# Attention with relative positions and a mixture of experts on one core: heads in pairs on two row halves, and the order of the work around them

## The chip, the cores and the metric

The kernel is one launch on one core of a Trainium2 chip. The metric is the device time of that launch in microseconds. TensorE is called PE here, VectorE DVE, ScalarE ACT, GpSimd POOL, and SyncE, which issues most DMAs, SP.

## The reference

`x` is 8 batches of 512 tokens of width 128. A layer norm, scaled and shifted per batch, feeds an attention of 16 heads of width 8 with relative positions; the result is gated per batch, added to `x`, normalised again and sent through a shared feed-forward block and two of eight experts per token.

```python
scores = einsum(Q, K) * scale                         # 512 x 512 per head
c2p = take_along_axis(einsum(Q, pos_key) * scale, clip(k - q + 64, 0, 127))
p2c = take_along_axis(einsum(K, pos_query) * scale, clip(q - k + 64, 0, 127)).swapaxes(-1, -2)
probs = softmax(scores + c2p + p2c)
ctx = probs @ V;  x = x + ga * (ctx @ Wo.T + bo)
x = x + gb * (shared(h) + sum over 2 of 8 experts (h))
```

There are 8 x 16 = 128 heads of 512 x 512 scores. Outside a band of 128 positions the two position terms are constant along a row or a column; inside the band each row is shifted by one against the row before it.

## The kernel before

**Heads and slots.** Every engine's program runs the same loop of slots, `slot(u)`, u from -16 on; slot u holds the four 128-row score tiles of head u in two halves of two tiles. Position h of a slot is u mod 16, and 16 slots are one batch. An engine works its list strictly in order and waits on counting semaphores.

**Rows.** q and k (f32) are split by POOL into three bf16 parts each (`split_qk`), written to DRAM (`write_parts`) and read back as stacks of 48 rows per head (`stack`, six DMAs for a group of four heads, `q_rows` and `k_rows`, L387 to L406), so that one bf16 product with six part pairs gives nearly f32 accuracy. Rows 64 to 72 hold the constants beyond the band (`end_rows`, `split_ends`, `write_ends`) and ones set once in setup (`fix_q_rows`, `fix_k_rows`).

**Windows.** Per head and side, `raw(u, k)` (L568) multiplies rows of q or k with a table of position differences: four products of 48 rows and 128 columns into PSUM bank 6, side 0 in half 0, side 1 in half 1. `make_skewed` (DVE, L1183) adds the step mask that POOL made (`step_mask`, L1006) and writes `stage`; SP writes it to DRAM with a row pitch of 256 floats (`write_skewed`, L372) and reads it back with a pitch of 255 (`load_skewed`, L361 and L362), which shifts each row. Query windows (`winc`) are added by DVE, key windows (`winp`) are transposed by PE into the score tile. Raw products run `LEAD` = 4 heads ahead of the scores, window loads two.

**Scores.** `scores(u, i)` (L584) makes two bf16 products of 73 rows into one of the PSUM banks 0 to 2 and adds two transposed key windows; in tiles 0 and 3 one of them has 64 rows only (L597, L601). DVE forms the negated sum with the query windows and its row minimum (`score_min`, L1194), ACT the exponential (L876). One slot later PE transposes the probabilities (L612) into banks 3 and 4, ACT copies them to `pT` (L870), and `times_v` (through the helper at L511) multiplies a group of four heads with v, each in 32 of the 128 columns of PE, in positions 1 and 2 modulo 4. `copy_pv` and `turn_context` follow.

**Work of the next and of the last batch** is spread over the positions: for the next batch row normalising (POOL, L998, position 0), hT (1), q and k (2), `split_qk` (3), end rows (4), step columns (5), `split_ends` (6), values (8), `parts_to_dram` (8); for the last batch the output projection (5), row statistics (6, ACT with two table loads in 7), `h2_rows` (8), router logits (12), `choose` (13), `places` (14) and `to_experts`, eight scatters by POOL (15). Banks 7 and, before the loop, others serve these products in the order that `aux_order` lists.

**After the loop** come the shared block, then 39 tiles of 256 rows by expert, then the sums. They are not touched.

## Time and profile before

| | |
|---|---|
| three runs | 1235.44, 1217.38, 1228.59 us; median 1228.59 |
| profiled execution | 1220.55 us, span 1218.7 us |
| mean granted TensorE clock | 0.947 of 2.4 GHz |
| busy: PE, DVE, ACT, POOL | 1095.7, 750.2, 740.0, 610.7 us |
| DMA | 303.14 MB, 249 GB/s over the span |

PE is busy in nine tenths of the span. A busy PE is not PE at its peak: products are pipelined, and the starts of successive ones say more than their lengths.

### The profile page before, as it was taken

The page shows a single profiled execution, that of the slowest core. Times are in us where ns is not written, and L with a number is a line of the kernel's source. Part 1 is how long each engine was busy: PE and PEld are TensorE (multiplying, and loading weights), DVE is VectorE, ACT ScalarE, POOL GpSimd, SP SyncE. Part 2 cuts the span into 40 slices and gives each one's busy share as a digit, 9 for nine tenths or more (in the row PEclk, how much of TensorE's full clock was granted, in tenths as well). Part 3 has the DMA queues.
Part 4 walks back from the last instruction along what each step waited for, and adds up shares of the span by engine and source line. Part 5 has one row for each costly group of instructions (what it writes and reads, how often), then busy time and mean ns, then how long its engine had stood idle before and what let it go on. Part 6 is the DMA issues. An engine that isn't in the chain of part 4 may idle for free.

```text
span 1218.7 us, 25043 instructions
## 1 busy us (share of the span) xinstructions
PE 1095.7 (90%) x8215; PEld 788.9 (65%) x8215; DVE 750.2 (62%) x2101; ACT 740.0 (61%) x1312; POOL 610.7 (50%) x583
## 2 busy tenths in 40 slices
PE   4299999999999999999899899999999988999980
PEld 3176667665666666676667666666666557999980
DVE  7676567685657665766767576667655463333336
ACT  2377677876766676668667777777777511333330
POOL 5355246547534863675376558626242221444445
PEclk8589999998989999999999999999989999999995
DMA  9899998998898999998998999999976352666646
GB/s 254 206 304 269 307 304 248 287 311 253 238 301 248 284 264 302 279 261 264 320 292 245 291 292 282 264 310 277 306 236 173 84 157 60 201 207 207 202 149 211
DMA packets 372044, 303.14 MB, mean 249 GB/s; under 512 B 26845, under 2 KB 360222, under 8 KB 371774
## 3 DMA queue, kind: packets, MB, share of 16 engines
q1 hardware_dynamic: 360896, 288.00, 82.2%
q0 software_dynamic: 4544, 9.38, 2.1%
q10 hardware_dynamic: 6478, 4.17, 1.2%
q8 instruction: 68, 1.11, 0.4%
q14 instruction: 58, 0.48, 0.1%
HBM read 202.56 MB, written 100.92 MB: 249 GB/s over the span
## 4 chain that ended last, share of the span: by engine, by line
PE 64%; DVE 11%; DMA 8%; SPq 5%; issue 4%; ACT 4%; POOL 3%; DVEq 0%; POOLq 0%
PE ps L511 39%; PE ps L612 13%; PE ps L514 9%; DMA winp<-skewed 6%; DVE score L1194 2%; POOL expert_rows L1049 2%; ACT pT L870 1%; DVE stage L1183 1%; ACT score L876 1%; DMA pT<-expert_rows 1%; POOL x_pair L998 1%; ACT L901 1%; ACT L899 1%; SPq L372 1%; PE ps L787 1%
## 5 line engine op out<-in xcount | busy, mean ns | idle before, releaser
L1006 POOL TENSOR_TENSOR mask_t<-mask_sb,D_sb 128x512 f32<-128x512 f32 x256 | 265.6, 1048 | 355.9 <-DVE stage L1183 355.8
L1194 DVE CUSTOM_DVE_ANT_0 score<-ps,winc 128x512 f32<-128x512 f32 x512 | 332.8, 686 | 127.8 <-PE ps L514 122.7
L870 ACT ACTIVATE pT<-ps 128x512 f32<-128x512 f32 x512 | 278.7, 595 | 208.1 <-PE ps L612 201.6
L876 ACT ACTIVATE score<-score,low 128x512 f32<-128x512 f32 x512 | 341.5, 720 | 16.4 <-DVE low L1194 16.1
L612 PE MATMUL ps<-id_sb,score 128*128 128x128 f32 x2048 | 281.3, 282 | 9.9 <-ACT pT L870 9.9
L612 PEld LDWEIGHTS ps<-id_sb,score 128*128 128x128 f32 x2048 | 231.9, 144 | 21.0 <-issue 10.4
L514 PE MATMUL ps<-id_sb,winp 128*128 128x128 f32 (+1 forms) x1024 | 235.8, 288 | 0.0
L1183 DVE TENSOR_TENSOR stage<-ps,mask_t 128x512 f32<-128x512 f32 x256 | 176.0, 688 | 77.8 <-PE ps L511 64.1
L511 PE MATMUL ps<-k_rows,q_rows 73*128 73x320 bf16 (+3 forms) x1024 | 202.4, 279 | 16.0 <-DMA winp<-skewed 15.7
L514 PEld LDWEIGHTS ps<-id_sb,winp 128*128 128x128 f32 (+1 forms) x1024 | 137.5, 142 | 70.7 <-issue 29.6
L511 PE MATMUL ps<-pT 128*128 128x128 f32 (+1 forms) x940 | 160.9, 328 | 6.9 <-DMA pT<-in_wpq 6.1
L511 PEld LDWEIGHTS ps<-pT 128*128 128x128 f32 x940 | 145.0, 191 | 19.1 <-DMA pT<-in_wpq 6.1
L511 PEld LDWEIGHTS ps<-k_rows,q_rows 73*128 73x128 bf16 x1024 | 87.9, 106 | 96.0 <-issue 63.3
L1078 POOL DMA_INDIRECT token_rows<-pT,to_u x78 | 74.7, 957 | 120.0 <-ACT pT L971 69.8
L511 PE MATMUL ps<-pT,v_sb 128*32 128x512 f32 x1024 | 129.3, 625 | 0.7 <-ACT pT L870 0.7
L1049 POOL DMA_INDIRECT expert_rows<-rows,idx_u x64 | 62.6, 979 | 67.3 <-DVE idx_u L1274 49.2
L963 ACT ACTIVATE pT<-ps 128x512 f32<-128x512 f32 x39 | 23.3, 599 | 95.7 <-PE ps L511 95.7
L511 PE MATMUL ps<-table,k_rows 48*128 48x128 bf16 x512 | 51.8, 223 | 17.4 <-DVE stage L1183 17.3
L511 PE MATMUL ps<-table,q_rows 48*128 48x128 bf16 x512 | 52.4, 225 | 13.7 <-DMA k_rows<-end_parts 10.8
L511 PEld LDWEIGHTS ps<-pT,v_sb 128*32 128x32 f32 x1024 | 27.6, 111 | 49.2 <-issue 42.2
L511 PEld LDWEIGHTS ps<-table,k_rows 48*128 48x128 bf16 x512 | 29.8, 96 | 43.4 <-issue 43.3
L511 PEld LDWEIGHTS ps<-table,q_rows 48*128 48x128 bf16 x512 | 29.7, 96 | 38.4 <-issue 36.0
(197 smaller groups left out, 989.3 us busy)
## 6 DMA issues: line engine op xcount, KB each, us to landing
skewed<-stage SPq DMA_DIRECT2D x256, 256.0 KB, 4.1
winc<-skewed SPq DMA_DIRECT2D x128, 512.0 KB, 5.3
winp<-skewed SPq DMA_DIRECT2D x128, 512.0 KB, 6.5
pT<-in_w_cat SPq DMA_DIRECT2D x39, 576.0 KB, 4.0
k_rows<-parts SPq DMA_DIRECT2D x64, 168.0 KB
q_rows<-parts SPq DMA_DIRECT2D x32, 192.0 KB
parts<-part SPq DMA_DIRECT2D x14, 384.0 KB
pT<-expert_rows SPq DMA_DIRECT2D x39, 130.0 KB, 2.2
```

What stands on the lines that cost most here:

```text
L372: sp.dma_start(dst, stage[:, u % 2, NB * k:NB * (k + 1), :]).then_inc(w_out[u % 2], 16)
L511: return pe.matmul(o, l, r_, start=start, stop=stop)
L514: return pe.matmul(o, src, ident_, start=start, stop=stop, is_transpose=True)
L612: last = pe.transpose(ps[:, PT_BANK + o % 2, j * P:(j + 1) * P], score[:, o % NS, j * P:(j + 1) * P], id_sb[:, :])
L870: act.activation(pT[:, u % NPT, :, i * P:(i + 1) * P], ps[:, PT_BANK + o % 2, :].rearrange("p (n q) -> p n q", n=NB), ACT.Copy).then_inc(p ...
L876: act.activation(score[:, o % NS, :], score[:, o % NS, :], ACT.Exp, scale=-1.0, bias=low[:, o % NS:o % NS + 1]).then_inc(exps, 1)
L963: act.activation(sil_t[t % 2][:, 0:2 * TR], ps[:, b0, :], ACT.Silu)
L1006: pool.tensor_tensor(mask_t[:, 2 * (u % 2) + k, :, :], mask_sb[:, :].unsqueeze(1).to_broadcast([P, NB, P]), D_sb[:, n % 2, k, :, h].unsque ...
L1049: pool.indirect_dma_start(slots_dram, bass.IndirectOffsetOnAxis(idx_u[:, k, t:t + 1], 0), rows2[:, k, t, :], None).then_inc(scattered, 16)
L1078: pool.indirect_dma_start(back_dram, bass.IndirectOffsetOnAxis(to_u[t % 4][:, s:s + 1], 0), yr[t % 3][:, s, :], None).then_inc(y_back[t % ...
L1183: dve.tensor_tensor(stage[:, u % 2, NB * k:NB * (k + 1), :], ps[:, RAW, :].rearrange("p (n s) -> p n s", n=NB), mask_t[:, 2 * (u % 2) + k, ...
L1194: dve.tensor_tensor_reduce(score[:, o % NS, :], ps[:, S_BANK + o % 3, :], winc[:, w0:w0 + T], -1.0, 3.0e38, ALU.add, ALU.min, low[:, o % N ...
```

## The change

- Heads go in pairs. Rows are 64 per head, two heads fill 128 partitions of `q_rows` and `k_rows`; end rows and constants have fixed places among the 64. The layout of the rows is made in DRAM (`qk_img`, one image for q, two for k; `tab_img` for the tables), whose constant rows are written once in setup by ACT's queue; `stack` has three DMAs.
- A slot now has tiles 2(u mod 2) and one more of both heads of a pair; `base_pair` makes their bf16 products, alternating between the heads, `turn_windows` adds the key windows of each; the 64-row transposes become products over 128 rows with 64 columns of the identity.
- `raw_pair` makes both heads' raw products of one side once per slot, behind the probability transposes of half 0, three pairs ahead. Score and raw tiles share banks 0, 1, 2 and 6 in a fixed order (`RING_SEQ`). `make_skewed` follows both heads' score passes in half 0.
- In DRAM a row of the skewed buffer holds its four blocks side by side (4 KB pitch), key windows are read as one run of 4 KB per partition; six slots in DRAM instead of four, four window slots in SBUF instead of three. SP loads a pair at a time, key side first; stage writes come late in the slot, `parts_to_dram` and `stack` behind them.
- The next batch's work comes two positions earlier (`PREP`); `split_qk` is spread over three positions, `to_experts` over two, `h2_rows` over two; POOL makes the masks first in each slot. `residual` moves from position 1 to 5.
- Setup: `fix_q_rows` and `fix_k_rows` go; images of constants are written instead, and the gaps of six skewed slots are cleared instead of four.

```diff
-LEAD = 4
+NPAIR = NH // 2
+PLEAD = 3
+PREP = 2
 RING = 3
+RPAIRS = RING * QG // 2
 KW = T - SPAN
 WIN = 256
 WT = 576
 WSLOT = 3 * WT + WIN
-NW = 3
-SK = 4
+NW = 4
+SK = 6
 NS = 8
 NPT = 6
 SEL = 32
@@ -42,9 +45,10 @@
 PARTS = (2, 0), (1, 0), (0, 0), (0, 1), (0, 2), (1, 1)
...
+HROWS = 64
+ROW_STEP = HROWS // D
+Q_END_ROWS = (6, 7, 14), (15, 22, 23)
+K_END_ROWS = 30, 31, 38
 
 RW = C + 2
...
+RING_BANKS = 0, 1, 2, 6
...
+def ring_order():
+    seq = []
+    for u in range(-H, NH + H):
+        for half in range(2):
+            k, i = u // 2, 2 * (u % 2) + half
+            if 0 <= k < NPAIR:
+                seq += [("s", score_count(2 * k + a, i)) for a in range(2)]
+            if half == 0 and 0 <= k + PLEAD < NPAIR:
+                seq += [("r", raw_count(2 * (k + PLEAD) + a, u % 2)) for a in range(2)]
+    return seq
+
+
+RING_SEQ = ring_order()
+RING_AT = {item: i for i, item in enumerate(RING_SEQ)}
+
+
+def ring_bank(kind, count):
+    return RING_BANKS[RING_AT[kind, count] % 4]
...
+        def write_k_parts(eng, i):
+            j, step, count = ROWS_OF_PART[1][i]
+            for img in (1, 2):
+                dst = bass.AP(qk_img.tensor, img * IMG + j * T, [[ROW_STEP * T, P], [step * T, count], [1, T]])
+                eng.dma_start(dst, part[i][:, 1, :].unsqueeze(1).to_broadcast([P, count, T])).then_inc(parts_out, 16)
...
+            def skew_at(u, side):
+                return ((u % SK) * 2 + side) * P * NB * WIN + P
+
+            def load_query_side(u):
+                sp.wait_ge(w_out[0][u % 2], slot_count(u, 2))
                 if u >= NW:
-                    sp.wait_ge(scored, 4 * (u - NW) + 4)
-                    sp.wait_ge(s_ps, 4 * (u - NW) + 4)
+                    sp.wait_ge(scored, score_count(u - NW, NB - 1) + 1)
                 else:
                     sp.wait_ge(zero_set, 2)
-                src = (u % SK) * 8 * P * WIN + P
                 dst = bass.AP(winc, (u % NW) * WSLOT, [[NW * WSLOT, P], [WT, NB], [1, WIN]])
-                sp.dma_start(dst, bass.AP(skew_dram, src, [[WIN - 1, P], [P * WIN, NB], [1, WIN]])).then_inc(c_in[u % NW], 16)
-                sp.dma_start(winp[:, u % NW, :, :], bass.AP(skew_dram, src + NB * P * WIN, [[WIN - 1, P], [P * WIN, NB], [1, WIN]])).then_inc(p_in[u % NW], 16)
-
-            def write_skewed(u, k):
-                sp.wait_ge(m_done, 2 * u + k + 1)
+                src = bass.AP(skew_dram, skew_at(u, 0), [[NB * WIN - 1, P], [WIN, NB], [1, WIN]])
+                sp.dma_start(dst, src).then_inc(c_in[u % NW], 16)
+
+            def load_key_side(u):
+                sp.wait_ge(w_out[1][u % 2], slot_count(u, 2))
+                if u >= NW:
+                    sp.wait_ge(s_ps, score_count(u - NW, NB - 1) + 1)
+                else:
+                    sp.wait_ge(zero_set, 2)
+                src = bass.AP(skew_dram, skew_at(u, 1), [[NB * WIN - 1, P], [1, NB * WIN]])
+                sp.dma_start(winp[:, u % NW, :, :].rearrange("p n w -> p (n w)"), src).then_inc(p_in[u % NW], 16)
+
+            def write_skewed(u, side):
+                sp.wait_ge(m_done, raw_count(u, side) + 1)
                 if u >= SK:
                     v = u - SK
-                    sp.wait_ge((c_in, p_in)[k][v % NW], slot_count(v, NW))
+                    sp.wait_ge((c_in, p_in)[side][v % NW], slot_count(v, NW))
                 else:
                     sp.wait_ge(gaps_zeroed, 16 * (SK + 1))
-                dst = bass.AP(skew_dram, ((u % SK) * 8 + NB * k) * P * WIN + P, [[WIN, P], [P * WIN, NB], [1, P]])
-                sp.dma_start(dst, stage[:, u % 2, NB * k:NB * (k + 1), :]).then_inc(w_out[u % 2], 16)
+                dst = bass.AP(skew_dram, skew_at(u, side), [[NB * WIN, P], [WIN, NB], [1, P]])
+                sp.dma_start(dst, stage[:, u % 2, NB * side:NB * (side + 1), :]).then_inc(w_out[side][u % 2], 16)
...
             def stack(g):
-                n, r0, h0 = g // QG, ring(QG * g), QG * (g % QG)
+                n, h0 = g // QG, QG * (g % QG)
+                g0 = 2 * (g % RING)
                 sp.wait_ge(parts_out, 16 * N_PARTS * (n + 1))
                 if g >= RING:
                     sp.wait_ge(s_ps, 16 * (g - RING) + 16)
-                else:
-                    sp.wait_ge(q_fixed, g + 1)
-                    sp.wait_ge(k_fixed, 2 * g + 2)
                 done = stacked[g % RING]
-                sp.dma_start(q_rows[0:QK_ROWS, r0:r0 + QG, :], parts_dram[0, h0:h0 + QG, :, :].rearrange("h r t -> r h t")).then_inc(done, 16)
+                sp.dma_start(q_rows[:, g0:g0 + 2, :], qk_img[0, h0:h0 + QG].rearrange("(g a) r t -> (a r) g t", a=2)).then_inc(done, 16)
                 for seg in range(2):
                     k0 = SPAN * (1 - seg)
-                    sp.dma_start(k_rows[0:QK_ROWS, r0:r0 + QG, seg, :],
-                                 parts_dram[1, h0:h0 + QG, :, k0:k0 + KW].rearrange("h r t -> r h t")).then_inc(done, 16)
-                src = bass.AP(ends_dram.tensor, h0 * T, [[H * T, 2], [2 * 2 * H * T, 3], [T, QG], [1, T]])
-                sp.dma_start(q_rows[CONST:CONST + 6, r0:r0 + QG, :], src).then_inc(done, 16)
-                for seg in range(2):
-                    side, k0 = 1 - seg, SPAN * (1 - seg)
-                    src = bass.AP(ends_dram.tensor, ((2 + side) * H + h0) * T + k0, [[2 * 2 * H * T, 3], [T, QG], [1, KW]])
-                    sp.dma_start(k_rows[CONST + 6:ROWS, r0:r0 + QG, seg, :], src).then_inc(done, 16)
+                    sp.dma_start(k_rows[:, g0:g0 + 2, seg, :],
+                                 qk_img[2 - seg, h0:h0 + QG, :, k0:k0 + KW].rearrange("(g a) r t -> (a r) g t", a=2)).then_inc(done, 16)
 
             def slot(u):
-                h, n, p = u % H, u // H + 1, u // H - 1
-                if 0 <= u + 2 < NH:
-                    load_skewed(u + 2)
+                h, p = u % H, u // H - 1
+                hp, n = (u + PREP) % H, (u + PREP) // H + 1
+                k = u // 2
+                if u % 2 == 0 and 0 <= k + 1 < NPAIR:
+                    for a in range(2):
+                        load_key_side(2 * (k + 1) + a)
+                    for a in range(2):
+                        load_query_side(2 * (k + 1) + a)
...
+                if hp == 8 and 0 < n < B:
+                    ends_to_dram(n)
+                if 0 <= k + PLEAD < NPAIR:
+                    for a in range(2):
+                        write_skewed(2 * (k + PLEAD) + a, u % 2)
+                if hp == 7 and 0 < n < B:
+                    parts_to_dram(n)
+                if (u + 9) % QG == 0 and 0 <= (u + 9) // QG < NG:
+                    stack((u + 9) // QG)
...
+            def bank_free(kind, count):
+                at = RING_AT[kind, count]
+                if at >= 4:
+                    was, n = RING_SEQ[at - 4]
+                    pe.wait_ge(scored if was == "s" else m_done, n + 1)
+
+            def raw_pair(k, side):
+                heads = 2 * k, 2 * k + 1
+                if k == 0:
+                    pe.wait_ge(tab_in, 32)
+                g = heads[0] // QG
+                pe.wait_ge(stacked[g % RING], stack_count(g))
+                for u in heads:
+                    bank_free("r", raw_count(u, side))
                 for t in range(NB):
-                    if k == 0:
-                        left = q_rows[0:QK_ROWS, r, t * P:(t + 1) * P]
-                    else:
-                        off = (t - 1) * P if t > 0 else KW - SPAN
-                        left = kf[:, off:off + P]
-                    last = mm(ps[:, RAW, t * P:(t + 1) * P], left, tables[k][:, h, :])
-                last.then_inc(raw_ps, 1)
-
-            def scores(u, i):
-                o, r = 4 * u + i, ring(u)
-                bank = S_BANK + o % 3
-                if o >= 3:
-                    pe.wait_ge(scored, o - 2)
+                    for u in heads:
+                        lo, hi = half_rows(u)
+                        if side == 0:
+                            left = q_rows[lo:hi, k % RPAIRS, t * P:(t + 1) * P]
+                        else:
+                            off = (t - 1) * P if t > 0 else KW - SPAN
+                            left = k_rows[lo:hi, k % RPAIRS, :, :].rearrange("p s t -> p (s t)")[:, off:off + P]
+                        bank = ring_bank("r", raw_count(u, side))
+                        last = mm(ps[:, bank, t * P:(t + 1) * P], left, tables[side][lo:hi, (u % H) // 2, :])
+                        if t == NB - 1:
+                            last.then_inc(raw_ps, 1)
+
+            def base_pair(k, i):
+                heads = 2 * k, 2 * k + 1
+                for u in heads:
+                    bank_free("s", score_count(u, i))
+                cut = i * P + SPAN
+                for seg in (1, 0):
+                    for u in heads:
+                        lo, hi = half_rows(u)
+                        bank = ring_bank("s", score_count(u, i))
+                        q = q_rows[lo:hi, k % RPAIRS, i * P:(i + 1) * P]
+                        if seg == 1:
+                            mm(ps[:, bank, 0:cut], q, k_rows[lo:hi, k % RPAIRS, 1, 0:cut], True, False)
+                        else:
+                            mm(ps[:, bank, cut:T], q, k_rows[lo:hi, k % RPAIRS, 0, cut - SPAN:KW], False, False)
+
...
-                    turn(ps[:, bank, 0:SPAN], w[SPAN:P, 0, P:WIN], id_sb[SPAN:P, SPAN:P], False, False)
+                    mm(ps[:, bank, 0:SPAN], w[:, 0, P:WIN], id_sb[:, SPAN:P], False, False)
                 else:
                     turn(ps[:, bank, cut - P:cut], w[:, i, P:WIN], id_sb[:, :], False, False)
                 if i == NB - 1:
-                    last = turn(ps[:, bank, cut:T], w[0:SPAN, 0, 0:P], id_sb[0:SPAN, 0:SPAN], False, True)
+                    last = mm(ps[:, bank, cut:T], w[:, 0, 0:P], id_sb[:, 0:SPAN], False, True)
                 else:
                     last = turn(ps[:, bank, cut:cut + P], w[:, i + 1, 0:P], id_sb[:, :], False, True)
                 last.then_inc(s_ps, 1)
...
+                k, kt = u // 2, (u - 1) // 2
                 for half in range(2):
-                    if 0 <= u < NH:
-                        scores(u, 2 * half)
-                        scores(u, 2 * half + 1)
-                    if 0 <= u - 1 < NH:
-                        turn_probs(u - 1, 2 * half)
-                        turn_probs(u - 1, 2 * half + 1)
+                    i, it = 2 * (u % 2) + half, 2 * ((u - 1) % 2) + half
+                    if 0 <= k < NPAIR:
+                        base_pair(k, i)
+                        turn_windows(2 * k, i)
+                        turn_windows(2 * k + 1, i)
+                    if 0 <= kt < NPAIR:
+                        turn_probs(2 * kt, it)
+                        turn_probs(2 * kt + 1, it)
+                    if half == 0 and 0 <= k + PLEAD < NPAIR:
+                        raw_pair(k + PLEAD, u % 2)
...
-                    if 0 <= u + LEAD < NH:
-                        raw(u + LEAD, half)
...
+            act.wait_ge(rows_fixed, 4)
+            for k in range(2):
+                act.dma_start(tab_img[k].rearrange("(g a) r s -> (a r) g s", a=2),
+                              q_rows[:, 3:4, 0:P].to_broadcast([P, H // 2, P])).then_inc(tab_zeroed, 16)
+            for i in range(3):
+                act.dma_start(qk_img[i, 0:H].rearrange("(g a) r t -> (a r) g t", a=2),
+                              q_rows[:, i:i + 1, :].to_broadcast([P, H // 2, T])).then_inc(img_fixed, 16)
             act.wait_ge(zero_set, 1)
-            for s in range(SK):
-                gaps = bass.AP(skew_dram, s * 8 * P * WIN, [[WIN, P], [P * WIN, 8], [1, P]])
-                act.dma_start(gaps, winc[:, 0:8 * P].rearrange("p (n w) -> p n w", n=8)).then_inc(gaps_zeroed, 16)
-            act.dma_start(bass.AP(skew_dram, SK * 8 * P * WIN, [[1, P]]), winc[0:1, 0:P]).then_inc(gaps_zeroed, 16)
-            act.wait_ge(own_in, 16 * 4)
-            fix_k_rows(0, 0)
-            fix_k_rows(0, 1)
+            clear_gaps(0)
+            clear_gaps(1)
+            act.wait_ge(img_fixed, 48)
...
-                if h == 0 and 0 < n < B:
+                h, p = u % H, u // H - 1
+                hp, n = (u + PREP) % H, (u + PREP) // H + 1
+                k = (u + 1) // 2 + PLEAD
+                if 0 <= k < NPAIR:
+                    for a in range(2):
+                        step_mask(2 * k + a, (u + 1) % 2)
+                if hp == 0 and 0 < n < B:
                     normal(n)
-                if h == 1 and p >= 0:
+                if h == 0 and p >= 1:
+                    to_experts(p - 1, 1)
+                if h == 5 and p >= 0:
                     residual(p)
-                for k in range(2):
-                    if 0 <= u + LEAD + 1 < NH:
-                        step_mask(u + LEAD + 1, k)
-                if h == 3 and 0 < n < B:
-                    split_qk(n)
-                if h == 6 and 0 < n < B:
+                if 3 <= hp <= 5 and 0 < n < B:
+                    split_qk(n, hp - 3)
+                if hp == 6 and 0 < n < B:
                     split_ends(n)
                 if h == 8 and p >= 0:
                     h2_rows(p)
+                if h == 9 and p >= 0:
+                    h2_sides(p)
                 if h == 15 and p >= 0:
-                    to_experts(p)
+                    to_experts(p, 0)
...
-                        score_min(u, 2 * half + 1)
+                    i = 2 * (u % 2) + half
+                    if 0 <= k < NPAIR:
+                        score_min(2 * k, i)
+                        score_min(2 * k + 1, i)
                     if half == 0:
-                        if h == 1 and prep:
+                        if hp == 1 and prep:
                             h_cols(n)
...
-                        make_skewed(u + LEAD, half)
-
+                    if half == 0 and 0 <= k + PLEAD < NPAIR:
+                        make_skewed(2 * (k + PLEAD), u % 2)
+                        make_skewed(2 * (k + PLEAD) + 1, u % 2)
```

## Rows read from the trace of the kernel before

**Rows 1.** The page: span of the profiled execution.
```profile
span 1218.7 us, 25043 instructions
```
**Rows 2.** Windows (stretch: length, busy by engine, clock, DMA share, GB/s): attention.
```profile
57.80:941.00 883.20, 840.95 (x6750) 581.33 (x6750) 588.84 (x1698) 639.41 (x1104) 479.29 (x455) 0.97 0.96 277
```
**Rows 3.** Timeline of PE by form (start, length, what), one plain slot.
```profile
501.50 0.39 PE L511 MATMUL ps<-table,q_rows 48*128 48x128 bf16 x4
501.83 0.39 PE L511 MATMUL ps<-k_rows,q_rows 73*128 73x320 bf16 x2
...
502.28 0.38 PE L511 MATMUL ps<-k_rows,q_rows 73*128 73x448 bf16 x2
...
502.94 1.09 PE L612 MATMUL ps<-id_sb,score 128*128 128x128 f32 x8
503.97 0.40 PE L511 MATMUL ps<-table,k_rows 48*128 48x128 bf16 x4
...
505.43 1.03 PE L612 MATMUL ps<-id_sb,score 128*128 128x128 f32 x8
506.39 0.39 PE L511 MATMUL ps<-table,q_rows 48*128 48x128 bf16 x4
```
**Rows 4.** Timeline: ACT's copies and exponentials of one half; weight loads of eight transposes.
```profile
500.74 1.09 ACT L870 ACTIVATE pT<-ps 128x512 f32<-128x512 f32 x2 [1.03 <-PE ps L612]
501.71 1.33 ACT L876 ACTIVATE score<-score,low 128x512 f32<-128x512 f32 x2
...
502.94 0.86 PEld L612 LDWEIGHTS ps<-id_sb,score 128*128 128x128 f32 x8
```
**Rows 5.** Windows: batch of heads 64 to 79; positions 0, 2, 5, 8, 9, 10, 13, 14; next batch's position 1.
```profile
505.18:614.35 109.17, 103.90 (x864) 72.11 (x863) 75.52 (x220) 80.42 (x140) 64.31 (x62) 1.00 0.99 286
505.18:510.08 4.90, 4.90 (x42) 3.73 (x41) 3.91 (x11) 4.62 (x9) 4.25 (x6) 1.00 0.78 221
517.51:525.98 8.47, 8.47 (x62) 4.69 (x61) 5.22 (x12) 5.21 (x9) 4.07 (x5) 1.00 1.10 288
537.21:546.64 9.43, 9.43 (x84) 6.96 (x83) 4.89 (x12) 4.78 (x9) 5.38 (x7) 1.00 1.08 274
558.99:566.22 7.23, 6.03 (x50) 4.63 (x49) 4.51 (x11) 6.90 (x13) 7.02 (x8) 1.00 0.91 259
566.22:572.97 6.75, 6.75 (x58) 4.15 (x57) 3.91 (x10) 5.37 (x10) 5.00 (x5) 1.00 0.86 265
572.97:582.23 9.26, 7.24 (x62) 4.60 (x61) 3.91 (x10) 5.69 (x10) 2.10 (x2) 1.00 1.08 262
593.50:601.70 8.20, 8.20 (x72) 5.59 (x70) 7.29 (x33) 6.06 (x13) 2.10 (x2) 1.00 1.10 320
601.70:609.02 7.32, 5.76 (x48) 3.20 (x48) 5.59 (x22) 4.86 (x9) 3.18 (x4) 1.00 1.04 298
619.24:628.33 9.09, 7.38 (x62) 4.57 (x61) 4.63 (x12) 5.36 (x10) 9.09 (x10) 1.00 1.10 337
```
**Rows 6.** Groups by form (busy, mean ns): products with v, whole f32 products, narrow ones.
```profile
L511 PE MATMUL ps<-pT,v_sb 128*32 128x512 f32 x1024 | 129.3, 625 | 0.7 <-ACT pT L870 0.7
...
L511 PE MATMUL ps<-qk,winc 128*128 128x512 f32 x84 | 40.5, 622 | 3.0 <-DVE winp L1283 2.7 <-DVE x_pair L1283 0.3
...
L511 PE MATMUL ps<-step_vec,qk 128*128 128x16 f32 x112 | 15.3, 266 | 0.0
```
**Rows 7.** Windows with mostly 1 KB packets; 512 B; stacking loads; 4 KB.
```profile
566.00:568.00 2.00, 2.00 (x20) 1.68 (x20) 1.58 (x6) 1.88 (x4) 2.00 (x2) 1.00 1.09 385
571.50:573.50 2.00, 2.00 (x19) 1.13 (x12) 0.53 (x1) 0.37 (x1) 0.71 (x1) 1.00 1.05 297
517.50:520.00 2.50, 2.50 (x19) 1.64 (x18) 1.62 (x5) 1.61 (x4) 1.56 (x2) 1.00 1.14 175
1196.00:1200.00 4.00, 0.00 (x0) 0.00 (x0) 3.90 (x5) 0.00 (x0) 2.50 (x2) 0.50 1.02 418
```
**Rows 8.** Timeline of PE: the first raw product of the kernel.
```profile
43.73 0.58 PE L511 MATMUL ps<-table,q_rows 48*128 48x128 bf16 x4 [10.84 <-DMA k_rows<-end_parts]
```

324 lines of the change are left out of this document (159 added, 165 removed).

## The prediction

> **What bounds the kernel now.** I read the page first and cut its span of 1218.7 us [rows 1] into three parts with the windows view: 57.8 us before the first score product, 883.2 us of attention over 128 heads, 277.7 us for the experts and the sums. The change lies in the first two. In the attention part PE is busy 841 of 883 us and the DMA engines have a mean share of 0.96, so two resources are near their ends [rows 2].
>
> Next the PE timeline of one slot with nothing else in it (head 64, two halves; read the start column) [rows 3]. Raw products 0.33 us, two score tiles with their window transposes 1.11, eight probability transposes 1.03, then 1.46 for the next raw products and score tiles and 0.96 for transposes: 4.89 us. An ordinary score tile takes 0.45 (501.83 to 502.28): two transposes of 0.11 (eight take 0.86 in their weight loads [rows 4]) and 0.23 for 512 bf16 columns. The tile with a 64-row transpose (502.28 to 502.94) took 0.66, so such a tile takes 0.21 more than an ordinary one; there are two in a slot. Four raw products of 128 columns need 0.22 of their 0.33, and 0.96 less 0.87 is 0.09: PE loses about 0.09 us each time it goes from 128-row to 64-row operands or back. There are eight such changes in a slot.
>
> ACT beside it: two copies 1.09 and two exponentials 1.33 per half, so 4.84 per slot [rows 4]. In a plain slot PE beats ACT by 0.05 us only. That is the number that decides the size of the gain.
>
> **The slots of one batch** [rows 5]. The whole batch (heads 64 to 79) takes 109.2 us, 103.9 of them PE. The rows give what is added to 4.89: 1.86 for the product with the values (position 9: 6.75), 1.72 for q and k (position 2: 8.47), 2.68 for output projection and step columns (position 5: 9.43; eight records at 0.13 make 1.0 of it, as with the narrow products of [rows 6]), 1.1 for the values' projection (position 8, by PE's 6.03). Waits: position 8 loses 1.2 us to ACT (6.90 busy of 7.23, with table loads), position 14 loses 1.6 behind VectorE's expert choice, position 10 loses 2.0 right after the parts' rewriting, at a DMA share of 1.08, and the next batch's position 1 loses 1.7 while POOL, busy 9.09 of 9.09, finishes the scatters of position 15 before it normalises rows.
>
> **The change, part by part.**
>
> *Pairs on two row halves.* Two heads' bf16 products sit on rows 0 to 63 and 64 to 127 and write two PSUM banks. No row here shows two row halves at once. The nearest are column quarters: 512 products with the values take 129.3 us, 0.25 each, while 42 whole ones take 40.5, 0.96 each [rows 6]: four at once run 3.8 times as fast. So I take the pair in the time of one: base products of a slot 4 x 0.23 = 0.92 become 0.46, raw products 0.44 become 0.22. The bound from the other side is no overlap, 0.68 us per slot more. A price by a page alone: the Trainium skill ("TensorE: Matmul & The Clock Gate", part 3) gives 3.07 times for four row tiles, four in 1.3 times the time of one; by it the pair would cost up to 0.2 us more in a slot, and the sum would be some 11 us longer.
>
> *Changes of row mode.* Raw products now stand once per slot, behind the turned probabilities and ahead of the next base products, and the 64-row transposes become 128-row products: four changes of 0.09 are left, 0.36 for 0.72.
>
> *Boundary windows.* Two transposes per slot become full-precision products with a 128-column weight load. Nearest row: 56 such products of 16 columns, 112 records, 15.3 us, 0.27 each [rows 6]; 0.11 if they ran like a transpose. I take 0.27: 0.54.
>
> *Sum of a plain slot on PE:* 0.46 + 0.22 + six ordinary transposes 0.66 + 0.54 + sixteen 1.74 + 0.36 + 0.1 for weight loads left exposed = 4.08, for 4.89.
>
> *ACT's floor.* Its instructions do not change, so a plain slot ends at 4.84, not 4.08. The gain of 0.81 exists only where PE has other work.
>
> *VectorE and PSUM.* Four score passes and two stage adds, 3.91 us a slot [rows 5], stay under 4.84. Raw and score tiles now share four banks: the second half's base products wait for both heads' score passes (3.91 for four passes and two adds gives some 0.65 each), just when PE is through transposes and raw products. I charge 0.15 us in each of some nine PE-bound slots, 1.3 per batch; nothing if PE is later, 0.4 more per slot if the stage adds run into it.
>
> *POOL.* Masks first in the slot, split work in three, scatters in two fours, normalising two positions before they end: position 1's 1.7 us goes. The end-row split doubles its width, some 1.5 us of POOL, hidden by its slack (64.3 busy of 109.2).
>
> *SP and the queue.* Loads are issued per pair, two slots ahead as before; raw rows are written at least three slots before their load instead of two. The stacking DMAs fall from six to three per group and stand behind the stage writes; what queues behind their wait are the next pair's loads, with two slots to spare. The rewritten parts go in one slot, the ends in the next.
>
> *DMA volume*, in engine time at share 1 [rows 7]. 1 KB packets move 385 GB/s at share 1.09, so 353 at 1; 512 B packets 297 at 1.05, so 283; 4 KB ones 418 at 1.02, so 410; the stacking loads on 48 partitions only 175 at 1.14, so 154. Now: 0.99 x 6.82 = 6.75 us per slot, and the share tops out near 1.10, so DMA has about a tenth left. Key windows as 4 KB rows: -0.21. Key parts written twice: +0.14. Stacking: 573 KB at 154 is 0.93 per slot; 704 KB on all 128 partitions is 0.50 if it moves like other 1 KB packets, 1.14 if like now. I take the first, as every other load of the table spans 128 partitions. Total 6.25 (bound 6.89), over 1.10: 5.7 (6.3) us per slot, below the forecast 6.3 but without room in the second case. The Trainium skill ("SBUF — State Buffer", Door 1) states that DMA bandwidth follows how many of the 16 ports the partitions reach; by its formula partitions 0 to 47 reach eight, all 128 reach sixteen.
>
> *Setup.* Constant and zero images, three of 1 MB and two of 256 KB, two more gap images of 0.5 MB, and the key parts once more, nearly all written before the first stack: some 5.5 MB, about 16 us of engine time at 353 GB/s, against the stretch from 10 to 43.7 us when the first raw product waits 10.8 us for its rows [rows 8]. Part of it fits where the share is low. Twelve raw tiles rather than eight come before the first score, with four banks for them. I take +8 us, ends +2 and +16.
>
> **The sum.** After, with preparation two positions earlier: PE-bound positions 0, 1, 2, 3, 5, 6, 10 at 4.08 plus their extras (q and k 1.72; values product 1.86; that and end rows 0.8; four transposes 0.44 and step columns 1.7; 1.86 and output projection 1.0; 1.86 and values' projection 1.1; 1.86 and 0.44) = 45.1. Position 4 at ACT's 4.84 + 0.6 = 5.4; 11, 12, 15 at 4.84 to 5.0 = 14.8; 7 to 9 together at ACT's 3 x 4.84 + 3.1 for table loads and two small functions = 17.6; 13 and 14 at VectorE's 7.29 + 5.59 and its waits = 14.3. Together 97.2. I keep 2.5 us of the present waits and 1.3 for the banks: 101.0 against 109.2. Eight batches: -66. Setup +8, end unchanged. The profiled execution took 1220.55 (span 1218.7): 1220.5 - 66 + 8 = **1163 us**. It lies 8 us below the median of the three runs (1228.59), within their spread of 18, so the median after may be some us above the sum.
>
> **Rivals.**
> *A, no overlap of the row halves* (weight loads or products in turn). For: nothing here shows such a pair. Against: column tiles do overlap. Plain slot 4.76, the seven PE-bound positions +4.8, 11, 12 and 15 +1.7: 107.5 per batch, 1215 us.
> *B, slower: the new DRAM layout.* Query windows are read at a pitch of 4 KB instead of 1 KB. If they fell to the 154 of the stacking loads, demand would rise by 1.9 to 8.1 us per slot, over 1.10 is 7.4: 128 x 0.55 = +70, with setup +78: 1298. It decides from a demand of 7.5 per slot. Against: present windows also start at odd offsets and run at full rate.
> *C, the shared ring.* If the stage adds of both heads hold up the next base products whenever VectorE has side work, 0.4 us more in nine slots: 3.6 per batch, +29: 1192.
> *D, the clock.* PE idles more when ACT sets the pace. In the rows the granted clock stayed 1.00 through plain slots. At 1.2 GHz a plain slot's PE work is 8.2 us for ACT's 4.84; one such slot per batch costs 3.4, 27 us: 1190.
> *E, that it does less than it says:* the stage writes, loads and copies are the same, so if the whole part is DMA-bound the first three items move nothing: 6.89 over 1.10 gives 6.3 and the same time as the forecast; this changes no number.
>
> **Chances.** Forecast 0.62, A 0.13, B 0.06, C 0.12, D 0.07. Best case: all waits gone and setup +3, 1128; so the range for 8 in 10 is 1132 to 1215. About 2% (below 1196, above 1245) is what this measurement can tell from no change. Faster 0.71 (the forecast case less a little, over half of C and D), same 0.21 (A, the rest), slower 0.08.
>
> **What would show it.** Right: plain slots at 4.84 to 4.9 with ACT's idle before its copies gone there; base pairs of two heads starting within some ns; PE busy in the part near 740 us; four changes of row mode in a slot for eight; stacking loads no longer at 175 GB/s. Wrong: base or raw starts spaced as now (A), DMA share pinned at 1.10 in every slot with PE waiting for windows (B), PE waiting for the stage adds or score passes in most slots (C), a clock under 0.9 (D), or a first score product later than 75 us.

## The result and the profile after

The changed kernel took **1185.61 us** (median of 6 runs, 1183.38 to 1187.69); the kernel before took 1232.01 us in the same series. The ratio is 0.974, interval 0.970 to 0.979, so it is faster, by 2.6%. Ratios and their intervals leave disturbed executions aside, so they are not the quotients of the medians (here 0.962), and in one series below a single execution of 4421 us is left aside too. Run again as a control beside later kernels it gave 1187.08 us and 0.980 (0.971 to 0.988). The time lies in the forecast range and 23 us above the forecast of 1163. Against the profiled execution of before (1220.55) the sum promised 57.5 us; the profiled execution of after took 1186.05, 34.5 us less.

From the page of after: the span (of before: [rows 1]), busy times, all DMA traffic, and VectorE's stage adds (busy, mean ns of one, idle time before them and what ended it):

```profile
span 1184.2 us, 25482 instructions
...
PE 1015.3 (86%) x8407; PEld 729.3 (62%) x8407; DVE 747.8 (63%) x2103; ACT 725.3 (61%) x1306; POOL 626.8 (53%) x583
...
DMA packets 339380, 320.18 MB, mean 270 GB/s; under 512 B 23811, under 2 KB 311364, under 8 KB 339108
...
L1284 DVE TENSOR_TENSOR stage<-ps,mask_t 128x512 f32<-128x512 f32 x256 | 166.5, 684 | 60.4 <-DMA skewed<-stage 44.0
```

PE works 80 us less than before. New is the last figure: the stage adds (VectorE adds the step mask to the raw products and writes the buffer `stage`) wait 44.0 us for the write that empties their buffer; before it was 9.1.

The timeline of VectorE dates the first score pass of a kernel:

```profile
78.82 0.69 DVE L1295 CUSTOM_DVE_ANT_0 score<-ps,winc 128x512 f32<-128x512 f32 x1 [0.84 <-DMA winc<-skewed]
```

Before it came at 59.1 us. So the setup is 19.7 us longer where I had put 8, and the loop from first to last score pass takes 823.2 us where it took 877.1: 53.9 us less, not 66.

The same batch as in [rows 5], positions 1, 4, 5, 7, 8, 9, 11 and 15, in windows (length; busy time of PE, its weight loads, VectorE, ScalarE (ACT) and GpSimd (POOL); granted clock, DMA share, GB/s):

```profile
501.97:508.11 6.14, 5.67 (x58) 3.33 (x57) 3.72 (x12) 4.79 (x9) 5.98 (x5) 1.00 1.03 367
...
521.39:525.95 4.56, 4.56 (x47) 3.53 (x46) 3.90 (x10) 3.83 (x8) 4.33 (x5) 1.00 0.95 290
525.95:533.04 7.09, 7.09 (x70) 4.67 (x69) 4.51 (x11) 5.79 (x10) 5.35 (x6) 1.00 1.07 352
...
539.96:546.15 6.19, 5.14 (x50) 3.86 (x48) 4.27 (x13) 6.03 (x11) 2.06 (x3) 1.00 1.01 314
546.15:555.24 9.09, 5.81 (x40) 4.48 (x41) 3.99 (x10) 6.17 (x12) 6.42 (x7) 0.71 0.82 240
555.24:563.50 8.26, 8.26 (x62) 5.71 (x61) 3.82 (x11) 5.28 (x9) 4.58 (x5) 0.70 1.06 344
...
569.91:574.83 4.92, 4.88 (x50) 3.81 (x49) 4.19 (x13) 3.73 (x7) 1.59 (x2) 1.00 1.10 349
...
594.11:600.60 6.49, 5.54 (x54) 4.24 (x53) 5.01 (x16) 4.91 (x10) 5.40 (x6) 1.00 0.47 143
```

Below, a position's length is the median over batches 2 to 7 of the time from one head's first score pass to the next head's, in the profiled execution. Positions 7 to 9 take 6.63 + 9.09 + 7.63 = 23.4 us; the forecast was 17.6, and before they took 19.3. In position 8 no engine is busy for its whole length, and over positions 8 and 9 the granted clock has a mean of 0.71 and 0.70 of the full one.

The way into it, from SyncE's timeline of DMA issues (start, time in issuing) and one step of the chain of waits:

```profile
529.90 1.20 SPq L431 DMA_DIRECT2D skewed<-stage  x2
531.27 0.52 SPq L344 DMA_DIRECT2D qk_rows<-part  x1
531.83 2.24 SPq L350 DMA_DIRECT2D qk_rows<-part  x2
...
537.50 1.15 SPq L350 DMA_DIRECT2D qk_rows<-part  x2
538.75 0.90 SPq L421 DMA_DIRECT2D winp<-skewed  x2
539.74 0.93 SPq L412 DMA_DIRECT2D winc<-skewed  x2
540.73 0.55 SPq L355 DMA_DIRECT2D qk_rows<-e_part  x1
...
544.92 1.22 SPq L359 DMA_DIRECT2D qk_rows<-e_part  x1
546.25 4.44 SPq L431 DMA_DIRECT2D skewed<-stage  x4
```
```profile
546.25 6.00 DMA skewed<-stage
...
552.37 0.69 DVE stage L1284
```

From 531.27 to 546.14 SyncE issues the nine part writes, four window loads and six end-row writes; position 6's stage writes follow at 546.25 and land 6.00 us later, and only then can VectorE add the next raw products.

Where PE alone sets the pace, the forecast holds. The PE timeline of position 11, from the raw pair to the next slot's base pair:

```profile
570.89 0.40 PE L570 MATMUL ps<-table,k_rows 64*128 64x128 bf16 x8
571.22 0.66 PE L712 MATMUL ps<-id_sb,pvc 128*128 128x128 f32 x4
571.81 0.39 PE L570 MATMUL ps<-k_rows,q_rows 64*128 64x448 bf16 x4
572.13 0.33 PE L573 MATMUL ps<-id_sb,winp 128*128 128x128 f32 x1
572.30 0.33 PE L570 MATMUL ps<-id_sb,winp 128*128 128x64 f32 x2
572.47 0.28 PE L573 MATMUL ps<-id_sb,winp 128*128 128x128 f32 x1
572.59 0.33 PE L570 MATMUL ps<-id_sb,winp 128*128 128x64 f32 x2
572.76 1.04 PE L692 MATMUL ps<-id_sb,score 128*128 128x128 f32 x8
573.84 0.39 PE L570 MATMUL ps<-k_rows,q_rows 64*128 64x64 bf16 x4
```

Eight raw products of two heads take 0.33 us to the next work (570.89 to 571.22), as long as four of one head in [rows 3]; four base products take 0.32. The two heads' products start 3 to 4 ns apart in the trace.

### The profile page after: what moved, and what is told of

It is laid out like the page before. It is cut to its first block, busy times and chain, and to the rows that moved or that the text cites. A ratio compares the mean times of both kernels' runs of the same rounds, so it can differ in the third digit from the quotient of the medians.

```text
span 1184.2 us, 25482 instructions
## 1 busy us (share of the span) xinstructions
PE 1015.3 (86%) x8407; PEld 729.3 (62%) x8407; DVE 747.8 (63%) x2103; ACT 725.3 (61%) x1306; POOL 626.8 (53%) x583
## 4 chain that ended last, share of the span: by engine, by line
PE 50%; DMA 16%; DVE 15%; SPq 10%; issue 6%; ACT 2%; POOL 1%; DVEq 0%; POOLq 0%; ACTq 0%
PE ps L570 33%; PE ps L692 10%; DMA winc<-skewed 8%; PE ps L573 5%; DMA skewed<-stage 5%; DVE score L1295 4%; SPq L359 2%; DVE stage L1284 2%; SPq L350 2%; PE ps L712 1%; SPq L355 1%; DMA pT<-expert_rows 1%; SPq L344 1%; DVE q_rows L1212 1%; PE ps L871 1%
## 5 line engine op out<-in xcount | busy, mean ns | idle before, releaser
L692 PE MATMUL ps<-id_sb,score 128*128 128x128 f32 x2048 | 280.2, 282 | 10.5 <-ACT pT L954 10.5
L692 PEld LDWEIGHTS ps<-id_sb,score 128*128 128x128 f32 x2048 | 243.9, 148 | 13.0 <-issue 11.1
L1284 DVE TENSOR_TENSOR stage<-ps,mask_t 128x512 f32<-128x512 f32 x256 | 166.5, 684 | 60.4 <-DMA skewed<-stage 44.0
L573 PE MATMUL ps<-id_sb,winp 128*128 128x128 f32 x768 | 165.0, 298 | 0.0
L570 PE MATMUL ps<-k_rows,q_rows 64*128 64x192 bf16 (+3 forms) x1024 | 104.6, 282 | 50.3 <-DVE low L1295 28.4
L573 PEld LDWEIGHTS ps<-id_sb,winp 128*128 128x128 f32 x768 | 104.8, 161 | 43.8 <-issue 43.8
L570 PE MATMUL ps<-pT,v_sb 128*32 128x512 f32 x1024 | 125.2, 608 | 0.7 <-ACT pT L954 0.7
L570 PEld LDWEIGHTS ps<-k_rows,q_rows 64*128 64x128 bf16 x1024 | 32.9, 96 | 141.1 <-issue 62.8
L570 PEld LDWEIGHTS ps<-id_sb,winp 128*128 128x128 f32 x512 | 82.2, 207 | 17.6 <-issue 13.7
L570 PE MATMUL ps<-id_sb,winp 128*128 128x64 f32 x512 | 90.2, 270 | 2.3 <-DMA winp<-skewed 2.2
L1049 ACT ACTIVATE pT<-ps 128x512 f32<-128x512 f32 x39 | 23.4, 599 | 95.8 <-PE ps L570 95.8
L570 PE MATMUL ps<-table,q_rows 64*128 64x128 bf16 x512 | 26.7, 227 | 30.9 <-DMA k_rows<-qk_rows 29.8
L1552 DVE TENSOR_TENSOR pT<-pT,ps 128x256 f32<-128x256 f32 x39 | 16.4, 421 | 56.2 <-ACT pT L1050 55.8
```

The source lines that it names most:

```text
L570: return pe.matmul(o, l, r_, start=start, stop=stop)
L573: return pe.matmul(o, src, ident_, start=start, stop=stop, is_transpose=True)
L692: last = pe.transpose(ps[:, PT_BANK + o % 2, j * P:(j + 1) * P], score[:, o % NS, j * P:(j + 1) * P], id_sb[:, :])
L1284: dve.tensor_tensor(stage[:, u % 2, NB * side:NB * (side + 1), :], ps[:, ring_bank("r", r), :].rearrange("p (n s) -> p n s", n=NB), mask_t ...
```

## The experiments

All times are medians in us; a ratio is to the kernel before on the same chip. The kernel before gave 1216 to 1231 in these series and the ratios of unlike series carry that, so kernels are compared first with the control, and by stages of their traces.

**SyncE's order, three ways.** First: position 6's end rows behind its stage writes (cut; `+` is new, `-` gone).

```
+ for a in range(2): write_skewed(2 * (k + PLEAD) + a, u % 2)
  if hp == 8 and 0 < n < B: ends_to_dram(n)
- for a in range(2): write_skewed(2 * (k + PLEAD) + a, u % 2)
```

> The six end-row DMAs of position 6 are issued behind that slot's two stage writes instead of ahead of them; nothing else changes. Theory 1 (SyncE's queue): positions 7 to 9 take 23.4 us instead of the forecast 17.6 because the stage writes stand behind 5.4 us of end-row issues (540.73 to 546.15), so the stage buffers come free late and PE idles and loses its clock. Then VectorE's waits for the stage writes fall from 44 us to under 20 in total, positions 7 to 9 fall to 18 to 20 us and the time by 25 to 38 us, to about 1148 to 1160. Theory 2 (shared ring of banks or the clock by itself, whatever SyncE does): positions 7 to 9 stay above 22 us and the time within 8 us of 1185.6.

1194.72, ratio 0.980 (0.973 to 0.986). Position 8 fell from 9.1 to 5.3 us, and position 9 rose from 7.6 to 11.3. The chain of waits shows what is late now: the window loads of the next pair, issued behind the parts.

```profile
550.22 0.40 SPq L421
...
551.69 6.61 DMA winc<-skewed
```

Second: the same DMAs over positions 4 to 7 (`parts_to_dram(n, (0,))` at hp 6, `(1, 2)` at hp 7; ends `(0, 1)` at hp 8, `(2,)` at hp 9).

> The fifteen DMAs that rewrite the parts and end rows of the next batch stay, but are spread over four positions, each behind that slot's stage writes: three parts at position 4, six at 5, four end rows at 6, two at 7 ahead of the stacking loads. Theory 1 (SyncE's queue): as for the kernel with the end rows behind, and a few us better, since the pair loads of position 6 stand behind six issues instead of nine: positions 7 to 9 at 17.6 to 19.5 us, the time 28 to 42 us lower, 1143 to 1158. Theory 2 (ring or clock): within 8 us of 1185.6.

1204.51, 0.989 (0.982 to 0.996): position 9 took 13.2 us. Third: parts right behind the window loads of positions 4 and 6, ends at 7, the next group's stacking loads at 8.

> The parts are issued right behind the window loads and stage writes of the two even positions 4 and 6 (1.2 MB each), the end rows at position 7, the stacking loads of the next batch's first group at position 8 instead of 7, so no window load stands directly behind more than 0.4 MB of rewriting; the volume stays. Theory 3 (backlog) in its mild form, that only what stands directly ahead of a load counts: positions 7 to 9 at 18 to 20 us and the time down by 20 to 35 us. In its strict form (the queue is full from position 5 to 9 in any order, shares of 1.05 to 1.1): positions 7 to 10 together lose the same 6 us wherever it stands, time within 8 us of the control. Theory 1 (SyncE's issue time ahead of the stage writes) expects the same gain as the mild form.

1206.95, 0.990 (0.985 to 0.994): positions 7 to 9 fell to 20.0, but position 10 rose from 6.4 to 12.7 us; its raw products wait 5.1 us for the stacking loads, which this order had put one slot later. So the issue order alone was not the cause (my first theory fell): in all three, what was taken from one place came back at the next deadline.

**The bytes.** From the second batch on, no parts and end rows are written at all, so every batch works on the first one's q and k (cut):

```
  def parts_to_dram(n): sp.wait_ge(qk_parts, n + 1)
- for i in range(3): write_q_parts(sp, i); write_k_parts(sp, i)
```

> The changed kernel, unaltered, as the control beside the other three on the same chip, since the kernel before gave 1216 us in one series and 1232 in another. Every theory expects 1180 to 1190 us; if it gives 1170 to 1175 here, the first four experiments each cost some 12 us more than they seem to.

> The fifteen DMAs that rewrite parts and end rows are left out from the second batch on, so every batch uses the q and k of the first (2.69 MB of 32.9 MB of a batch's traffic go); all other work stays. Theory 3, formed after two orders of SyncE's issues moved the stall from position 8 to position 9 and did not shorten it: the stall of positions 7 to 9 is the backlog that 2.7 MB at about 350 GB/s (7.7 us) makes in the DMA queue ahead of the next windows. Then positions 7 to 9 fall from 23.4 to 16.5 to 18.5 us, the granted clock stays above 0.95 there and the time falls by 35 to 48 us, to 1138 to 1150. Rival (ring of four banks, with VectorE's side work of positions 5 to 8): positions 7 to 9 stay above 21 us.

Control 1187.08; without the writes 1143.55, ratio 0.941 (0.932 to 0.951): 43.5 us. Its windows of positions 7 to 9:

```profile
519.92:524.84 4.92, 4.89 (x50) 3.79 (x48) 4.19 (x13) 4.77 (x9) 1.59 (x2) 1.00 0.42 123
524.84:530.67 5.83, 4.21 (x42) 2.96 (x40) 3.81 (x13) 5.82 (x11) 4.87 (x7) 1.00 0.93 277
530.67:537.02 6.35, 6.18 (x62) 3.71 (x61) 3.81 (x10) 6.29 (x12) 6.35 (x6) 1.00 1.04 341
```

Together 17.1 us, of which ACT is busy 16.9 (4.77, 5.82 and 6.29); that is the floor that the forecast had put there, and the clock is 1.00. All other positions kept their lengths within 0.5 us. PE's work in position 9 is 6.18 here and 8.26 at a clock of 0.70: the clock makes about 2 of the 6 us, as a consequence of the stall. Next, one of the two copies of the key parts is left out, so that the other copy keeps the first batch's keys (`for img in (1,)` on SyncE's part writes):

> From the second batch on the key parts are written to one of their two images only (0.79 MB of the 2.69 MB of rewriting go; the other image keeps the first batch's keys); everything else stays. Theory 3 (the backlog of the rewriting in the DMA queue): leaving all of it out gave 43.5 us, so 29% of it gives 12 to 18 us, 1169 to 1175, taken from positions 8 and 9. Rival (a threshold: the stall comes from where the writes stand, or from the last of the end rows, not from their bytes): less than 5 us, or, if the backlog just fits then, over 25.

1169.03 (1170.51 with the execution of 4421 us counted), 0.955 (0.948 to 0.963): 18 us below the control, which ran in another series, and positions 7 to 9 at 20.2 for its 22.9. The doubled key parts, which this change brought in, cost 2.6 us a batch, more than the 1.7 that POOL's order was to give.

**Earlier, with a second set of images**, so that parts need not wait for the last group's loads:

```
- qk_img = dram("qk_rows", [3, 2 * H, HROWS, T], BF16).ap()
+ qk_img = dram("qk_rows", [6, 2 * H, HROWS, T], BF16).ap()
+ if 4 <= hp <= 6 and 0 < n < B: parts_to_dram(n, hp - 4, u)
```

> The images of parts in DRAM get a second set, used by every other batch, so that a part no longer waits until the last group of the batch before is loaded: the three parts go out at positions 2, 3 and 4, as GpSimd finishes them, behind those slots' stage writes, the end rows at position 6. The bytes stay, and 0.8 MB of constants are copied once. Theory 3, mild form (the queue has room before position 5, where slots are set by PE): positions 7 to 9 fall from 23.4 to 17.5 to 20 us without longer slots at 2 to 5, the time by 20 to 38 us, 1149 to 1167. Strict form (shares of 1.03 to 1.08 at positions 1 to 3 mean that the queue is full there too): the stall moves to positions 4 to 7 and the time stays within 8 us of 1187.

1185.06, 0.970 (0.964 to 0.976), no change against the control. Positions 7 to 9 fell to 20.7 and position 5 rose from 7.1 to 8.9 us:

```profile
528.22:536.82 8.60, 8.60 (x87) 5.91 (x86) 4.51 (x12) 6.58 (x12) 5.34 (x6) 1.00 1.03 341
...
548.77:556.37 7.60, 5.54 (x42) 4.20 (x41) 3.82 (x12) 7.09 (x14) 6.20 (x8) 0.78 0.62 182
```

**Fewer bytes, nothing left out.** The key parts are written once, both key tiles are loaded from that image, and two small DMAs (16 partitions) lay the other side's constant rows over the second tile one slot later.

```
- qk_img[2 - seg, h0:h0 + QG, :, k0:k0 + KW]
+ qk_img[1, h0:h0 + QG, :, k0:k0 + KW]
+ for j in range(NP, ROW_STEP): sp.dma_start(k_rows rows j of each octet, image 2 rows j)
```

> The key parts are written once, and both key tiles are loaded from that one image; of the second image only the two constant rows of each octet are loaded over the second tile, by two small DMAs a slot later (57 KB). The bytes of the rewriting fall from 2.69 to 1.90 MB per batch, and the result stays the reference's. Theory 3 (the DMA queue's backlog, by bytes): as with one key copy left out, which gave 16.6 us: 1169 to 1177, unless the two added small DMAs per group, which read 16 partitions only, take it back (bound 1183). Rival (that gain came from the keys that were left out having been wrong, or from fewer issues): within 4 us of 1187.

1243.22, 1.011 (1.007 to 1.016): slower. A wait stands high in the waits view (us in total, times, longest):

```profile
PE ps L583 <- DMA k_rows<-qk_rows: 89.2, 26, 25.1
```

The longest, 25.1, lies in the setup, where the changed kernel has one of 24.6; the other 64 us are new. Positions 2 and 10 took 10.8 and 10.7 us: the small DMAs stand behind stage writes and miss the raw products two slots on. And positions 7 to 9 stayed at 23.4, though this kernel rewrites as few bytes as the one with a key copy left out: so bytes alone do not decide. The same two DMAs from GpSimd's queue, with the setup of the next paragraph:

> The version with one write of the key parts and small constant images again, but the two small DMAs of constant rows are issued by GpSimd behind its masks, on its own queue, instead of by SyncE a slot later. In the last series PE waited 89 us in 26 waits for k_rows at positions 2 and 10: those two DMAs stood on SyncE's queue behind 8 us of stage writes and window loads and missed the raw products two slots later. If it was this place in the queue, positions 2 and 10 return to 6.8 and 6.5 us, and the gain of fewer bytes shows: 16 us below the small constants alone, 1158 to 1170. Rival (16 partitions at a stride of eight are slow in themselves, whatever the queue): positions 2 and 10 stay above 9 us and the time above 1200.

1216.86, 0.996 (0.992 to 0.999). Position 2 returned to 6.9 us, so their place in SyncE's queue was what made it late, and positions 7 to 9 took 17.7. But GpSimd now waits in order for the stacking loads ahead of its other work:

```profile
POOL k_rows L1116 <- DMA k_rows<-qk_rows: 171.2, 27, 17.4
```

Its normalised rows come late and PE waits for them in position 10 (11.9 us); positions 6 and 13 rose to 9.0 and 9.4. With the second set of images added to it:

> The same with the second set of images and the parts at positions 2 to 4. Mild form of theory 3 (with 0.8 MB fewer bytes the queue has room before position 5): 4 to 12 us below the version beside it, 1150 to 1163. Strict form (bytes decide, not their place): within 4 us of it.

1230.85, 1.004 (1.001 to 1.008); and on SyncE's queue, first without, then with that set:

> Both of these together. If the two gains add, the sum of the two differences from 1187: 1157 to 1167. If one bound hides the other (the backlog at the start of the loop), 1167 to 1175.

> Both, and the second set of images with the parts at positions 2 to 4. With 1.9 MB instead of 2.7 the queue may have room before position 5. Mild form of theory 3: 5 to 12 us below the version with both, 1148 to 1160. Strict form (the sum of bytes decides, not their place): within 4 us of the version with both.

1236.22 and 1221.02 (1.009 and 0.996; intervals 1.005 to 1.013 and 0.992 to 1.000). Whether these bytes can be saved at a profit without leaving work out stays open: both ways tried put a new wait in the place of the old one.

**The setup.** Constant columns on ScalarE, ten later loads ahead of the end rows' wait:

```
- dve.tensor_copy(q_rows[:, i, :], fixed_sb[:, i:i + 1].to_broadcast([P, T]))
+ act.activation(q_rows[:, i, :], fixed_sb[:, i:i + 1].to_broadcast([P, T]), ACT.Copy)
```

> Setup only: the three copies of constant columns (10.5 us on VectorE, beside GpSimd's memsets) go to ScalarE, and the ten setup loads that nothing before the first slot needs (8 us of SyncE's issues, 43.4 to 51.4) are issued ahead of the wait for the end rows' parts. Theory 1: both stand on the chain to the first score product, so it moves from 78.8 to 64 to 68 us and the time falls by 10 to 14 us, to about 1172 to 1176. Theory 2 (the setup is bound by the volume of images and gaps that it writes): the first score product moves by less than 5 us and the time by less than 5 us.

1185.84, 0.974 (0.967 to 0.981), first score pass at 77.1 us. In the groups of the first 14 us, after first, then this kernel:

```profile
L1212 DVE CAST q_rows<-fixed_sb 128x512 bf16<-128x512 f32 x3 | 10.5, 3538 | 1.2 <-DMA fixed_sb<-in_fixed 1.2
L1068 POOL MEMSET winc<- 128x6912 f32 x1 | 6.1, 6132 | 0.0
L1067 POOL MEMSET winp<- 128x4096 f32 x1 | 3.8, 3789 | 0.0
```
```profile
L1218 DVE COPY mod_t<-pT 128x2 f32<-128x2 f32 x1 | 3.2, 3217 | 0.0
L916 ACT ACTIVATE q_rows<-fixed_sb 128x512 bf16<-128x512 f32 x3 | 1.6, 612 | 0.0
```

The three copies had taken 0.65, 3.81 and 6.16 us each, the last two as long as GpSimd's two memsets beside them; ScalarE does them in 0.6. A copy of two columns now took 3.2 us in their place. What ate the rest: the 910 KB write of padding rows had come to stand ahead of the end rows, and at 48 to 52 us the DMA share is 0.50 while everything waits for them:

```profile
48.00:52.00 4.00, 0.00 (x0) 0.00 (x0) 0.00 (x0) 0.25 (x1) 0.00 (x0) 1.00 0.50 157
```

With that write moved into the loop (`if u == 2:`):

> Setup again. The constant columns are copied by ScalarE as before, the nine small setup loads stay ahead of the end rows, but the 910 KB write of padding rows, which in the last trial came to stand in the queue ahead of the end rows (stack waited until 53.0 us at a DMA share of 0.5), goes behind the first window loads of the loop. Theory 1 (that write in the queue's order ate the gain): first score product at 64 to 70 us instead of 78.8, the time down by 9 to 14 us. Theory 2 (volume of images and gaps): first score product above 74 us, the time down by less than 5.

1184.25, 0.977 (0.974 to 0.981), first score pass at 75.1 us. With the second set of images as well:

> The second image with early parts, and the setup of the third trial (constant columns on ScalarE, small loads early, padding rows behind the first window loads) together. If the two gains add: 3 us below the version with the second image alone, so 1146 to 1164 in the mild form, 1180 to 1190 in the strict one.

1185.77, 0.972 (0.965 to 0.978); the two don't add, since the copy of constants moves the first score pass back to 79.2. Then, on top of the setup before that, the images of constants as two rows per octet:

```
+ for j in range(NP, ROW_STEP):
+     src = bass.AP(q_rows, j * QROW + i * T, [[ROW_STEP * QROW, P // ROW_STEP], [0, H // 2], [1, T]])
```

> Setup only: with the third trial's setup, and the five images of constants written as their two constant rows per octet alone (0.9 MB instead of 3.5 MB), since the parts cover all other rows. Theory 2 of the setup (volume: DMA shares of 1.03 to 1.17 from 12 to 44 us): the first score product moves from 75.1 us to 64 to 70 us and the time falls to 1172 to 1180. Rival (what is left of the setup is the chain of steps on VectorE, GpSimd and PE): the first score product stays above 73 us, the time at 1183 to 1187.

**1179.65**, 0.961 (0.955 to 0.968), first score pass at 68.1 us: the fastest kernel here that leaves nothing out, ahead of before and of the change (7 us below the control, in another series). So once the order was right, the volume was worth 7.0 us at the first score pass (75.1 to 68.1); the two steps before it together gave 3.7.

**Two row halves.** Both heads read rows 0 to 63 (`return 0, HROWS` in `half_rows`), so the odd head's own rows are left out.

> Both heads of a pair read rows 0 to 63 for their base and raw products, so the odd heads' scores are those of the even head's rows; number, size and order of all instructions stay. It takes away that two bf16 products can run at once on two row halves. Theory 1 (they run at once now): each slot costs PE 0.6 to 0.68 us more (0.43 for the base products, 0.21 for the raw ones), which shows in full where PE sets the pace: 8 to 10 slots of a batch, 4 to 6.5 us per batch, the time rises by 35 to 52 us to about 1220 to 1238. Theory 2 (they run in turn now): no change, 1180 to 1190.

1236.13, 1.015 (1.008 to 1.021): slower than before. The PE timeline of position 11:

```profile
596.98 0.62 PE L570 MATMUL ps<-table,k_rows 64*128 64x128 bf16 x8
597.53 0.66 PE L712 MATMUL ps<-id_sb,pvc 128*128 128x128 f32 x4
598.11 0.61 PE L570 MATMUL ps<-k_rows,q_rows 64*128 64x448 bf16 x4
598.65 0.33 PE L573 MATMUL ps<-id_sb,winp 128*128 128x128 f32 x1
```

To the next work 0.55 and 0.54 us instead of 0.33 and 0.32: 0.22 for each of three pairs in a slot, 0.66 in all, and positions 4, 5 and 6 are longer by 0.64 to 0.66. The overlap is worth about 49 us against the control, and more than the whole gain, since without it the kernel is slower than before.

**GpSimd's order undone** (masks behind the normalising, eight scatters at position 15):

> Of GpSimd's part of the change the order is undone: step masks behind the normalising and the residual in a slot, and all eight scatters at position 15 instead of four and four; the split in three stays. My forecast gave this order the 1.7 us that position 1 had lost, less what preparing two positions earlier already brings. Theory 1 (the order itself brings it): positions 15 and 0 lose 1 to 2 us per batch, the time rises by 7 to 16 us, 1194 to 1203. Theory 2 (preparing two positions earlier is what removed it, or the DMA backlog sets the time anyway): within 4 us of 1187.

1192.11, 0.976 (0.970 to 0.982). The time is 5 us above the control's, the ratio below the control's 0.980, so the times show no clear cost. In the traces the loop takes 830.8 us for 823.2: position 13 rose from 8.0 to 9.2 us, and 15, 0 and 1 did not move.

## Why the prediction held and where it failed

The time came out inside the range, but only part of the forecast gain came: a ratio of 0.974 for 0.947 (1163 to 1228.59), and 34.5 us for 57.5 between the profiled executions. The step that failed is the sum for positions 7 to 9.

**PE in a plain slot, 4.08: held.** Position 4 takes 4.04 us in the first batch. The step "I take the pair in the time of one" is shown by the run on one row half, and its "0.68 us per slot" by the measured 0.66. The Trainium skill ("TensorE: Matmul & The Clock Gate", part 3) has tiles on different rows run at once and starting some ns apart, as the 3 ns of this trace; the price that I had worked out from its 3.07, 0.2 us more in a slot, does not show. The boundary windows were over-priced: each takes 0.17 us to the next work (572.30 to 572.47, 572.59 to 572.76) and not 0.27.

**"A plain slot ends at 4.84", ACT's floor: held over a stretch, not slot by slot.** It holds for positions 7 to 9 without the rewriting (16.9 us of ACT in 17.1). But position 4 takes 4.56, with PE busy for all of it and ACT for 3.83, and in the first batch positions 4 and 12 take 4.04: ACT need not do a slot's whole work within that slot. Position 11's 4.92 is PE's (4.88 busy, ACT 3.73).

**PE-bound positions, 45.1: held.** Positions 0, 1, 2, 3, 5, 6 and 10 take 46.3 us; position 4 takes 4.6 for 5.4, and 13 with 14 takes 13.9, in two of six batches 15.5, for 14.3.

**Positions 7 to 9, "together at ACT's 3 x 4.84 + 3.1": failed, and this is the step that lost most.** They take 23.4. Without the rewriting they take 17.1, so the sum of their work was right and what the rewriting does to SyncE's queue was missing. The error stands in "5.7 us per slot, below the forecast 6.3": it set a mean of demand against a mean of time. The demand itself was sized well, 6.46 us per slot (share times length over the sixteen windows, 103.3 us) for 6.25. But traffic can't be stored. Window loads run one pair ahead into four slots and the stage has two, so what the queue leaves idle (a share of 0.47 in position 15; 0.42 and 0.53 in positions 7 and 15 without the rewriting) is lost, while 2.7 MB of rewriting must go in one piece between the last group's loads at position 3 and the next group's at 7: an estimated 7.7 us at 350 GB/s on top of window traffic that already fills it. No slot of this batch moves more than 367 GB/s. The Trainium skill ("DMA: Bandwidth & Descriptors", Where 436 GB/s comes from) puts the memory side of one core near 358 GB/s; by that the batch's 32.9 MB need an estimated 92 us of its 104.8. The trace agrees nearly: the batch's fullest slots move 352 to 367, and one slot of another batch 385. I priced the doubled key parts as 0.14 us of a slot's mean, 2.2 per batch of the queue's time, and counted none of it as time; one copy fewer was worth 2.6 us a batch.

One thing stays open. Fifteen DMAs fewer are fewer bytes in the queue and also less time of SyncE, whose issues follow one another from 531.27 to 546.14 while the DMA share has a mean of 1.05. The kernels without the rewriting drop both, the one that saves key bytes but has two small DMAs more on SyncE kept its 23.4 us, and with these two on GpSimd's queue it took 17.7, with other positions longer. So the runs show the rewriting as the cause, and not how its bytes and its issues share the 6 us.

**Rivals.** *E*, the DMA-bound loop, was named and set aside with "this changes no number"; it was the nearest to what happened. *D*, the clock, is real but second in line: 0.7 for two slots, about 2 us a batch, gone with the stall. *C*, the shared ring: PE waits 3.0 us a batch for stage adds, 2.7 of it in position 8 behind the late write, and none without the rewriting; for score passes it waits 3.2, and 2.3 without the rewriting, where I had 1.3. *A* is refuted. *B* too: slots with these loads move 350 GB/s and more.

**Position 15, "4.84 to 5.0": failed by 1.5 us.** Preparing two positions earlier puts the transposes of the next hidden columns into the slot of a context transpose. Both use the one side bank, and PE waits for VectorE between them:

```profile
596.99 0.66 PE L712 MATMUL ps<-id_sb,pvc 128*128 128x128 f32 x4 [0.91 <-DVE hT L1244]
```

I moved the work and counted neither its PE time in the new slot nor the bank.

**POOL, "position 1's 1.7 us goes": held in the total** (position 1 takes 6.14 for 8.26 before), but undoing the order left position 1 at 6.14 and cost time in position 13 instead, so the order was not what freed it. Preparing earlier is what is left; no run undid that alone.

**The stacking loads "at 353 GB/s": held.** Their 896-byte packets took 94 ns on 48 partitions and take 41 ns on 128 (medians), about 350 GB/s for 16 engines.

**Setup, +8, ends +2 and +16: failed, +19.7**, and the first score pass at 78.8 us is past the 75 named as a sign of being wrong. The volume term was right in kind and too small: 2.6 MB fewer moved the first score pass by 7.0 us. Two things had no term: three copies of constant columns, 10.5 us on VectorE ahead of everything else, and some 8 us of small loads and the padding write on SyncE ahead of the first stacking loads. Moving both gave only 3.7 us; a copy of two columns then took 3.2 us in the place of the three. The Trainium skill ("SBUF — State Buffer", SBUF: two separate sides) states that VectorE's two-port operations and GpSimd's take turns on a shared pair of ports, each for a whole instruction; the copies that last as long as the memsets agree with it.

**The sum of errors, and some luck.** A middle batch takes 104.9 us for the forecast 101.0: +5.8 for positions 7 to 9, +2.0 for 11, 12 and 15 (1.5 of it in 15), +1.2 in the PE-bound ones, -0.8 in 4 and -0.4 in 13 and 14, less the 3.8 kept for waits and banks. So it gained 4.3 us where I had 8.2, which over eight batches would leave 31 us missing. The loop misses only 12, because I took the 109.2 us of heads 64 to 79 for every batch: in the same execution of before, the third and fourth batch took 120.5 and 114.0, and after them 105.0 and 105.6; the last, with no rewriting in it, fell from 100.5 to 91.1. That part was luck. With 12 us more in the setup these are the 23 us that were missing.

## What to carry to other kernels

Where PE and the DMA queue are both near their ends, don't compare means: list for each slot what must have landed by when and how much stands ahead of it in the queue, and put every lump of traffic (here a rewriting of 2.7 MB between two deadlines) against the slack of just that stretch. Here other orders of the same DMAs moved the stall to the next deadline, and leaving DMAs out removed it; saving their bytes by way of two small late DMAs did not. When work is moved to another slot, look up what that slot already asks of its side bank.

## What the runs showed of the hardware

A copy of two columns on VectorE (one of a single column took 0.15 us) took 3.2 us beside a memset of 128x6912 on GpSimd, and ended with it. Issuing one and the same load on SyncE (`winp<-skewed`, 512 KB) took from 0.33 to 1.75 us in the changed kernel; what lengthens it is not shown. And bf16 products of 64 rows on two row halves, alternating between the heads, overlap in full: 0.32 us to the next work for a pair, and 0.54 when both heads use one half.
